# Softmax sums of two batches in one matmul section: a window-attention kernel on TensorE

**Profiler page.** How to read it: one execution, slowest core, us unless ns; L and a number is a source line. 1 busy time by engine, 2 the same in 40 slices (tenths; PEclk the granted TensorE clock), 3 DMA queues, 4 the chain that set the end, 5 groups by cost and what they waited for, 6 DMA issues and landing times. The chain is left out here.

```text
span 5515.2 us, 260286 instructions
## 1 busy us (share of the span) xinstructions
PE 5367.5 (97%) x103687; PEld 4263.6 (77%) x103687; DVE 4222.7 (77%) x8904; ACT 4087.8 (74%) x9010; POOL 3947.2 (72%) x2071
## 2 busy tenths in 40 slices
PE   7999999999999999999999999999999998899987
PEld 5777777777777777777777777777777776788776
DVE  6888888888888888888888888888888887233333
ACT  6777777777777777777777777777777775555554
POOL 5888888888888888888888888888888888000000
PEclk9999999999999999999999999999999999999999
DMA  4555555555555555555555555555555554999998
GB/s 118 160 160 158 158 161 157 157 162 156 157 162 157 158 161 157 159 158 158 161 156 156 163 156 158 160 158 159 157 156 163 157 156 134 373 415 415 401 370 322
DMA packets 544184, 1050.54 MB, mean 190 GB/s; under 512 B 99730, under 2 KB 301442, under 8 KB 544130
## 3 DMA queue, kind: packets, MB, share of 16 engines
q1 hardware_dynamic: 544130, 1049.79, 60.6%
HBM read 522.97 MB, written 314.70 MB: 152 GB/s over the span
## 5 line engine op out<-in xcount | busy, mean ns | idle before, releaser
L307 POOL TENSOR_TENSOR lg<-lg,mx 113x784 f32<-113x784 f32 x1024 | 1547.1, 1511 | 346.8 <-DVE mx L621 345.5
L615 DVE TENSOR_TENSOR lg<-s_bank,bias 113x784 f32<-113x784 f32 x1024 | 993.2, 970 | 585.0 <-PE s_bank L388 520.2
L472 ACT ACTIVATE pT<-p_bank 98x784 f32<-98x784 f32 x1024 | 844.3, 824 | 623.3 <-PE p_bank L372 593.3
L621 DVE TENSOR_REDUCE mx<-lg 113x16 f32<-113x784 f32 x1024 | 993.4, 970 | 56.9
L372 PE MATMUL p_bank<-identity,lg 113*98 113x113 f32 x8192 | 961.8, 260 | 3.7 <-ACT ou L484 2.5
L372 PEld LDWEIGHTS p_bank<-identity,lg 113*98 113x98 f32 x8192 | 839.7, 127 | 93.2 <-issue 55.8
L280 POOL TENSOR_TENSOR rs<-tok_var,minus_half 112x14 f32<-112x14 f32 x261 | 676.2, 2591 | 228.2 <-DVE tok_var L573 216.5
L295 POOL TENSOR_TENSOR acc<-acc,usq 112x896 f32<-112x896 f32 x256 | 744.3, 2908 | 0.0
L885 ACT ACTIVATE y<-bbank,c_col,a_col 128x256 f32<-128x256 f32 x816 | 460.3, 564 | 347.8 <-PE bbank L847 310.8
L954 DVE TENSOR_TENSOR yo<-bbank,xr 128x512 f32<-128x512 f32 x392 | 262.4, 689 | 524.5 <-DMA out<-yo 378.0
L388 PEld LDWEIGHTS s_bank<-kB,qT 32*49 32x49 f32 x32768 | 384.7, 118 | 358.0 <-issue 285.2
(11 more groups left out here) (107 smaller groups left out, 9378.4 us busy)
## 6 DMA issues: line engine op xcount, KB each, us to landing
xr<-x_rec SPq DMA_DIRECT2D x102, 2048.0 KB, 15.7
x_rec<-rec SPq DMA_DIRECT2D x256, 784.0 KB, 5.3
va<-vv SPq DMA_DIRECT2D x1024, 192.0 KB
xs<-in_x SPq DMA_DIRECT2D x256, 392.0 KB, 4.8
rec<-in_x SPq DMA_DIRECT2D x256, 392.0 KB
rden<-rden_rows SPq DMA_DIRECT2D x256, 392.0 KB
out<-yo SPq DMA_DIRECT2D x98, 1024.0 KB, 11.3
va<-vv SPq DMA_DIRECT2D x512, 8.0 KB
```

What stands on the lines that cost most here:

```text
L307: nc.gpsimd.tensor_tensor(lv, lv, mx[d % 2][:, :, None].to_broadcast([QR, NH * GP, N]), ALU.subtract).then_inc(shifted, 1)
L472: nc.scalar.activation(pT[d % 2][:, :].rearrange("p (w n) -> p w n", n=N), p_bank[0:N2, :, :].rearrange("p g (w n) -> p (g w) n", n=64)[:, ...
L615: nc.vector.tensor_tensor(lg[d][:, :, :, :], s_bank[0:QR, :, 0:GP * N2].rearrange("p j (g e) -> p j g e", g=GP), bias[:, :, None, :].to_br ...
L621: nc.vector.tensor_reduce(mx[d % 2][:, :], lg[d][:, :, :, :].rearrange("p j g (h m) -> p (j g h) m", m=N), AX_X, ALU.max).then_inc(max_rea ...
```

**Old kernel.**

| what | value |
|---|---|
| time, median of 3 runs | 5520.65 us (5516.57 to 5521.81) |
| profiled execution: time / span | 5517.36 us / 5515.2 us |
| TensorE matmuls busy | 5367.5 us (97%) |
| VectorE / ScalarE / GpSimd busy | 4222.7 / 4087.8 / 3947.2 us |
| sums on TensorE (L408) | 8192 records, 527.8 us, 328 ns each |
| value products (L402) | 32768 records, 572.7 us, 210 ns each |
| evacuation of the value products (L484) | 1024 instructions, 340 ns each |
| granted TensorE clock | 0.996 of full speed |

**Reference program.**

```python
# x: (16, 112, 112, 128) float32; windows of 7x7 = 49 tokens, 8 heads of 16
attn = jnp.einsum('bhnd,bhmd->bhnm', q, k)
attn = jax.nn.softmax(attn + bias[None], axis=-1)
o = jnp.einsum('bhnm,bhmd->bhnd', attn, v)
o = o.transpose(0, 2, 1, 3).reshape(-1, N, Cc)
o = o @ w_o + b_o
...
x = x + _L0_conv_ref(_ln_c(x), ...)          # attention on the normalised x
t = t + _L0_ffn_ref(_ln_t(t), ...)           # then a recurrence y = sigmoid(Wx_t + y V^T) over tokens
```

**Patch.** The exponentials go into four places of `pT`, one per batch of a strip, in place of two. The sums are made only at the odd places, for the batch of this place and the one before it, in one section of 392 columns. The evacuation of the sums is done once a pair, with 392 columns, and counts two. At even places the value products are followed directly by the shared group. The waits on the sums' semaphores are counted accordingly.

```diff
-        pT = [sb(f"pT{i}", [N2, GP * HP * N2]) for i in range(2)]
+        pT = sb("pT", [N2, DS, GP * HP * N2])
...
-                            at_least(pe, evac["D" if g else "av"], b)
+                            at_least(pe, evac["D" if g else "av"], DS * s + d // 2 * 2 - 2 if g else b)
...
-                                              pT[d % 2][:, col:col + N], start=True, stop=True,
+                                              pT[:, (d - 2) % 4, col:col + N], start=True, stop=True,
...
-                        for j in range(HP):
-                            mm = nc.tensor.matmul(p_bank[32 * j:32 * j + 32, 1, 0:WB * N], ones2[:, :],
-                                                  pT[d % 2][:, :].rearrange("p (g j e) -> p g j e", g=GP, j=HP)[:, :, j, :],
-                                                  start=True, stop=True, skip_group_check=True,
-                                                  tile_position=(0, 32 * j))
-                        mm.then_inc(psum["D"], 1)
+                        if d % 2:
+
+                            pair = pT[:, (d - 3) % 4:(d - 3) % 4 + 2, :]
+                            for j in range(HP):
+                                mm = nc.tensor.matmul(p_bank[32 * j:32 * j + 32, 1, 0:2 * WB * N], ones2[:, :],
+                                                      pair.rearrange("p b (g j e) -> p (b g) j e", g=GP, j=HP)[:, :, j, :],
+                                                      start=True, stop=True, skip_group_check=True,
+                                                      tile_position=(0, 32 * j))
+                            mm.then_inc(psum["D"], 1)
...
-                        at_least(act, psum["D"], b - 1)
-                        nc.scalar.activation(pT[d % 2][:, :].rearrange("p (w n) -> p w n", n=N),
+                        at_least(act, psum["D"], 2 * s + (d - 2) // 2 - 1)
+                        nc.scalar.activation(pT[:, (d - 2) % 4, :].rearrange("p (w n) -> p w n", n=N),
...
-                        act.wait_ge(psum["D"], b + 1)
-                        if d == 2:
-                            at_least(act, spread_in, 16 * (s - 1))
-                        nc.scalar.activation(den[par if d >= 2 else 1 - par][:, batch_cols], p_bank[:, 1, 0:WB * N],
-                                             ACT.Copy).then_inc(evac["D"], 1)
+                        if d % 2:
+                            act.wait_ge(psum["D"], 2 * s + d // 2)
+                            if d == 3:
+                                at_least(act, spread_in, 16 * (s - 1))
+                            pair_cols = slice(WB * N * ((d - 3) % 4), WB * N * ((d - 3) % 4 + 2))
+                            nc.scalar.activation(den[par if d >= 2 else 1 - par][:, pair_cols],
+                                                 p_bank[:, 1, 0:2 * WB * N], ACT.Copy).then_inc(evac["D"], 2)
```

**After the run.** The kernel now needs 0.83% more time.

The changed kernel takes 5562.74 us (median of 4 runs, 5557.55 to 5566.64) against 5521.23 us for the kernel before (4 runs): a ratio of 1.0083, with a 95% interval of 1.0064 to 1.0102. It is slower by some 35 to 56 us.

A forecast was written before the change was run, and what follows sets the result against it. TensorE was taken to bound the stretch where the change acts; -0.11 us for the joint section and +0.12 us for dearer value products came to about nothing, so 5516 us, no change, range 5482 to 5545 us.

The forecast's parts named there:

- what bounds the kernel: From 2000 to 4400 us TensorE is busy 2397.51 of 2400 us; a ScalarE instruction that goes away is worth nothing by itself.
- TensorE's own sum: Per pair of batches: joint section 0.11 us less, value products in even places 0.12 us more; net about nothing.
- -0.11 + 0.12 us: Per pair of batches on TensorE: 0.77 us for two sections of 0.88 us; value products 0.49 us before a full-array group.
- ScalarE's two copies become one of some 0.49 us, off the path: On ScalarE: the two copies of the sums merge into one of some 0.49 us that does not affect the time.
- The slower way: Fourth place: longer copy delays the exponential behind the query copy, 0.15 us in each of 256 strips, 5558 us; chance 0.23.

**Why the prediction was wrong.**

**The main cause.** The change makes the kernel about 41 us slower, mainly because the copy of the sums, now one of 0.50 us that starts only after a section of 0.77 us, stands in ScalarE's queue before the copy of the second query half in the fourth place. The query copy ends 0.62 us later against the section's start, but the transposes of the normalised input, which need the bank it empties, come only 0.33 us later. They had about 0.1 us to spare (0.62 - 0.33 - 0.18) and now wait: 0.949 us in place of 0.766 us, 0.183 us in 256 strips, 47 us. With the joint section in the second place only, they took 0.766 us and the kernel 5515.87 us; with it in the fourth place only, 0.947 us and 5579.02 us. With the whole change, and ScalarE's square moved out from before the query copy (GpSimd's two accumulations changed places to suit), they were back at 0.766 us and the kernel took 5541.72 us instead of 5562.74 us.

**The second cause.** Without sums in the third place TensorE goes from the token projection of the second place to the first query half in 7.21 us at best, where it took 7.54 us. VectorE's work between the two did not shrink with it: from its first read of the token projection to its first addition of the output projection it took 5.24 us on average, before 5.33 us. That addition has to empty the bank first. This costs 0.041 us a strip, 10 us, and 0.107 us with the square moved. With VectorE's three statistics moved behind that addition as well, the changed kernel took 5499.14 us, where the kernel before took 5519.56 us as it was and 5493.62 us with both moves. The two causes, 47 and 10 us, and TensorE's own -3 us make 54 us, and the attention phase of the profiled executions lasted 55.5 us longer. The executions differ by 40 us in all, as what follows that phase was 15 us shorter in that of the changed kernel; why is open.

**Right: what bounds the kernel.** TensorE was said to set the time and ScalarE's saved instructions to be worth nothing. ScalarE lost 69 us of busy time (4087.8 to 4018.5 us) and the kernel got slower.

**Right: TensorE's own sum.** The joint section was put at 0.77 us for two of 0.44 us, and the value products of the even places at 0.49 us because a full-array group follows them: about nothing in all. Measured: 0.771 us, 0.445 us, 0.489 us; a strip's value products and sums went from 3.286 to 3.273 us. The number of places where one kind of group ends and another begins stays the same, so the joint section has no such handover to save. Two sizes beside it were loose, and nothing hangs on them: -0.11 + 0.12 us twice a strip is some 5 us more and not the 5 us less of the forecast 5516 us, and a strip takes 18.05 us, not 17.95 us.

The Trainium skill, TensorEngine Tiling (Array Packing), Tiling Modes, states that a change of the tiling mode drains TensorE. The trace agrees with it: value products before the sums, in the same mode, cost 0.376 us, and 0.489 us before a full-array group. Wherever the tiles change in these strips, the next group starts 0.07 us before the modelled end of the one before it; between two full-array groups it is 0.16 us (the second query half, 0.93 us long, and the transposes that start 0.77 us after it).

**Wrong: "ScalarE's two copies become one of some 0.49 us, off the path".** This is the step that failed. The length was right (0.50 us), but the copy came on the path by way of its place in the queue: the transposes behind it cost 0.949 us in place of 0.766 us. Idle time over a long stretch (some 500 of 2400 us) says nothing about one bank with 0.1 us to spare.

**The slower way was named, with the wrong reader.** The prediction feared that the longer copy would delay the exponential behind the query copy by 0.15 us in each strip, for 5558 us, and gave "slower" 0.23. The delay was real, but its price counted only the longer copy (measured 0.17 us more) and not that the copy starts 0.47 us later, as ScalarE stands idle for 0.46 us until the joint section ends. That the time came out near 5558 us is luck. And the exponential was not the one to suffer: the value products follow the scores by 0.51 us before and after. It was the query copy itself, whose bank TensorE wants next. The prediction looked at the instruction behind it on ScalarE and not at the next writer of the bank. The range ended at 5545 us and should have reached past 5558 us.

**Not seen at all: the third place.** That sums taken away bring TensorE sooner to a bank that VectorE has yet to empty stood nowhere in the prediction. The kernel before already waited there, 18.6 us in all by its list of waits, and an average of only 0.07 us a strip hid how little room there was.

**What to carry to other kernels.**

On an engine that is full, a merged section is worth only the handovers that it really saves; count the changes from one kind of group to another before and after. When work moves between places, list for each shared bank who empties it and who writes it next, and compare both ends at that place: here 0.1 us of room decided, with a quarter of the emptying engine's time idle. If a merge only changes where waits fall, look for other work in front of the late step (here ScalarE's square and VectorE's statistics): moving both was worth 26 us to the kernel before, without the merge.

**What the runs showed that was not expected.**

VectorE's addition of the output bias, always the same 112x896 elements, took from 1.08 to 2.70 us in the kernel before, and its length goes with the wait of the first query half: of the strips between 400 and 4200 us none waited where it took under 1.8 us, and each of the 24 where it took over 2.2 us did, for 0.42 us on average. VectorE's and GpSimd's timelines of two neighbouring strips of the kernel with the square moved:

```profile
2000.69 1.66 DVE L636 TENSOR_TENSOR rec<-rec,bo 112x896 f32<-112x896 f32 x1
...
2018.58 2.01 DVE L636 TENSOR_TENSOR rec<-rec,bo 112x896 f32<-112x896 f32 x1
```

```profile
1999.89 1.51 POOL L307 TENSOR_TENSOR lg<-lg,mx 113x784 f32<-113x784 f32 x1
2001.35 2.96 POOL L301 TENSOR_TENSOR acc<-acc,rec 112x896 f32<-112x896 f32 x1
...
2018.15 1.50 POOL L307 TENSOR_TENSOR lg<-lg,mx 113x784 f32<-113x784 f32 x1
2019.61 2.95 POOL L301 TENSOR_TENSOR acc<-acc,rec 112x896 f32<-112x896 f32 x1
```

In both strips VectorE's addition ends 0.95 us after GpSimd's subtraction does (2002.35 after 2001.40, 2020.59 after 2019.65), however long before that it started; the same holds, within 0.01 us, for 205 of the 210 such additions between 400 and 4200 us in this kernel, and for as many in the kernel before. GpSimd's accumulation, which begins in that stretch, takes 2.95 us here, against 2.10 us for the same line at its old place; the other accumulation, which stood here in the changed kernel, took 2.93 us here and 2.10 us where it went. It looks as if each had waited for the other. The Trainium skill, SBUF — State Buffer, in the section on the two separate sides of SBUF, states that a VectorE operation with two SBUF inputs and a GpSimd operation that reads SBUF take their shared ports in turn, each for a whole instruction. The traces agree in these strips; no run here took one of the two away to show it.
